# A graph and expert kernel: combining the first experts' rows, layer norm and the relational table in one stage instead of two

## Chip, cores and metric

The kernel runs on one core of a Trainium2 chip. The metric is the device time of one execution in microseconds (us), as the median of several runs. Engines are named as in the profile: PE (TensorE), DVE (VectorE), ACT (ScalarE), POOL (GpSimd), SP (SyncE).

## What is computed

3125 nodes with 256 features go through four residual layers. The change lies between the second and the third:

```python
x = x + gat(layernorm(x))
y = y_tok * (prb * kept)[:, None]              # row of the chosen expert, weighed
y = jnp.nan_to_num(y, nan=0.0, posinf=10000.0, neginf=-10000.0)
x = x + y
n = layernorm(x)
xt = jnp.einsum('ni,rio->rno', n, W0)          # 8 relations, 256 x 256 each
msg = jax.nn.relu(xt[edge_type, src] + b0)     # then summed by dst; second layer with W1
x = x + rgcn(n)
x = x + experts_top2(layernorm(x))
```

## The kernel before

The nodes are padded to NT = 25 tiles of P = 128 rows, and D = 256. The residual `g.X` stays in SBUF. The program is a chain of stages; `stage` gives each its semaphores and ends it with a barrier of all engines. Inside a stage each engine has its own program, written out in order, and waits on semaphores.

`combine_stage` with `which` = 0 ends the first expert layer. POOL issues 25 indirect DMAs (L1832), each of which gathers 128 rows of 1 KB from `slots_out` into `Z`, one per tile. DVE takes them in five groups of five tiles. For each group it waits for the five gathers, multiplies by the weight (L1846), makes the three replacements of `nan_to_num` with three masks and three predicated copies (L1849 to L1854), and adds to `X` (L1855). PE, ACT and SP do nothing.

`rgcn_table_stage` follows. SP loads `W0` (2 MB) and the bias. ACT rounds the weights to fp32r (`w_hi`, L1968) and DVE takes the rest (`w_lo`, L1942). `layernorm` then works on all 25 tiles on DVE: 25 statistics (L345), seven small operations, a square root on ACT, five small operations, and 25 normalisations into `Y` (L367). PE turns each tile (L1917), and ACT copies it to `ACC` (L1973). After all of it, POOL rounds a turned tile to `x_hi` (L1906), DVE takes the rest `x_lo` (L1949), and a loop of 25 steps begins. A step has R2 = 4 groups of six products of 512 columns (L1930) into four PSUM banks; for each group DVE adds the bias into `rows` (L1960) and ACT applies ReLU (L1978), and SP stores the tile's eight rows per node (1 MB) to `rel_table` (L1991). The products of a bank wait until its bias sum of the step before is done (`s_add`); the halves of `rows` and of `x_hi`/`x_lo` alternate.

`combine_stage` with `which` = 1 closes the kernel, with two rows per node and no replacements.

Of the kernel before, what the change touches and what calls it, by code (L numbers as in the profile page):

```python
# [1811 lines left out]
def combine_stage(nc, g, which):  # L1812

    pre = f"cb{which}_"
# [3 lines left out]
    with ExitStack() as ctx:  # L1818
        sb = lambda n, s, d=F32: ctx.enter_context(nc.sbuf_tensor(pre + n, s, d))
        bad = sb("bad", [P, GT, D], I32)  # L1820
        low = sb("low", [P, 3, D])
# [4 lines left out]
        filled = g.YB[0:NE * B0 if which == 0 else NB1 * B1, :]  # L1826

        @block.gpsimd
        def _(pool):
            for t in range(NT):  # L1830
                for k in range(which + 1):
                    pool.indirect_dma_start(rows[k][:, t, :], None, filled, bass.IndirectOffsetOnAxis(g.gslot[:, k, t:t + 1], axis=0)).then_inc(s_g[t // GT], 16)  # L1832

        @block.vector
        def _(dve):
            step = Steps(dve, s_dve)
            if which == 0:
                for j, v in enumerate((0.0, 1.0e4, -1.0e4)):
                    step(dve.memset(low[:, j, :], v))
            for q in range(NG):  # L1840
                dve.wait_ge(s_g[q], 16 * GT * (which + 1))
                sl = slice(q * GT, (q + 1) * GT)
                x = g.X[:, sl, :]
                for k in range(which + 1):
                    r = rows[k][:, sl, :]
                    step(dve.tensor_tensor(r, r, bcast(g.wgt[:, k, sl], 2, D), ALU.mult))  # L1846
                    if which == 0:

                        step(dve.tensor_tensor(bad[:], r, r, ALU.not_equal))  # L1849
                        step(dve.copy_predicated(r, bad[:], bcast(low[:, 0, :], 1, GT)))  # L1850
                        step(dve.tensor_scalar(bad[:], r, 3.4028234e38, None, ALU.is_gt))
                        step(dve.copy_predicated(r, bad[:], bcast(low[:, 1, :], 1, GT)))
                        step(dve.tensor_scalar(bad[:], r, -3.4028234e38, None, ALU.is_lt))
                        step(dve.copy_predicated(r, bad[:], bcast(low[:, 2, :], 1, GT)))  # L1854
                    step(dve.tensor_tensor(x, x, r, ALU.add))  # L1855
                dve.sem_inc(s_x, 1)

        @block.sync
        def _(sp):
            if which == 1:  # L1860
                for q in range(NG):

                    sp.wait_ge(s_x, q + 1)
                    full = GT if q < NG - 1 else GT - 1
                    sp.dma_start(g.out[q * GT * P:(q * GT + full) * P, :].rearrange("(t p) d -> p t d", p=P), g.X[:, q * GT:q * GT + full, :]).then_inc(s_out, 16)
                sp.dma_start(g.out[(NT - 1) * P:N, :], g.X[0:LAST, NT - 1, :]).then_inc(s_out, 16)
                sp.wait_ge(s_out, 16 * (NG + 1))


def rgcn_table_stage(nc, g):  # L1870
# [3 lines left out]
    pre = "rg_"  # L1874
    W, bias = g.rW0, g.rb0
    R2 = NREL // 2
    with ExitStack() as ctx:
# [4 lines left out]
        ps_t = [ctx.enter_context(nc.psum_tensor(f"{pre}t{k}", [P, 512], F32)) for k in range(4)]  # L1882
        ps = [ctx.enter_context(nc.psum_tensor(f"{pre}p{k}", [P, 512], F32)) for k in range(4)]
        s_ld = g.sem(pre + "load"); s_dve = g.sem(pre + "dve"); s_var = g.sem(pre + "var"); s_sq = g.sem(pre + "sqrt")
        s_ln = g.sem(pre + "ln"); s_tr = g.sem(pre + "tr"); s_T = g.sem(pre + "T")
        s_xs = g.sem(pre + "xs"); s_mm = g.sem(pre + "mm"); s_add = g.sem(pre + "add"); s_relu = g.sem(pre + "relu")
        s_turn = g.sem(pre + "turn"); s_whi = g.sem(pre + "w_hi"); s_wlo = g.sem(pre + "w_lo"); s_xl = g.sem(pre + "x_lo")
        s_st = [g.sem(f"{pre}st{k}") for k in range(2)]
        block = ctx.enter_context(nc.Block())

        def rounds(eng, body):

            with eng.Fori(0, NT // 2) as i:
                body(i * 2, i, 0)
                body(i * 2 + 1, i, 1)
            body(NT - 1, NT // 2, 0)

        @block.gpsimd
        def _(pool):
            pool.wait_ge(s_T, NT)  # L1900

            def stage(t, i, par):

                pool.wait_ge(s_mm, t * R2 + R2)
                pool.sem_inc(s_turn, 1)
                pool.tensor_copy(x_hi[:, par], g.ACC[:, :, bass.ds(t * P, P)]).then_inc(s_xs, 1)  # L1906

            rounds(pool, stage)
# [207 lines left out]
```

## Time and profile before

| | us |
|---|---|
| median of 3 runs | 3048.46 (3046.3 to 3048.89) |
| the profiled execution | 3047.59 |
| its span in the trace | 3045.8 |
| first gather of the first combination starts | 1042.49 |
| last addition to X ends | 1106.55 |
| first product of the table starts | 1145.78 |
| last ReLU of the table ends | 1284.86 |
| first work of the stage behind it (ACT, L1125) | 1289.96 |

Start times count from the span's start. The two stages in question fill the stretch from 1041.9 to 1290. Over the whole span PE is busy 56%, DVE 49%, POOL 46%, ACT 30%. A group's mean duration includes the time in which an operation overlaps the next on the same engine, so on ACT and PE the distance between two starts is shorter than a duration.

### The profile page before, as it was taken

How to read it: one execution, taken by the hardware profiler on the slowest of the kernel's cores; microseconds unless marked ns; L12 is line 12 of the kernel's file. 1: busy time of each engine (PE TensorE's matmuls, PEld its weight loads, DVE VectorE, ACT ScalarE, POOL GpSimd, SP SyncE). 2: the span in 40 equal slices, each digit the busy share in tenths (PEclk: the TensorE clock that was granted, in tenths of full speed). 3: DMA queues.
4: the chain of work that ended last, by engine and by line, in shares of the span. 5: the costliest groups of instructions: out<-in, count | busy, mean ns of one | idle time of the engine just before them, and what ended most of it. 6: DMA issues, size and time to landing. Idle time of an engine off the chain costs nothing. (4 is left out here: it accounts for less than half of the span.)

```text
span 3045.8 us, 36918 instructions
## 1 busy us (share of the span) xinstructions
PE 1694.8 (56%) x9758; PEld 1179.7 (39%) x9758; DVE 1497.3 (49%) x4319; ACT 923.2 (30%) x2300; POOL 1399.1 (46%) x1479
## 2 busy tenths in 40 slices
PE   3466666662299509836565663333333506898970
PEld 2233333332288507713333331001100405888860
DVE  4466666658166585523333332222122615787863
ACT  1333333331055314411111111000000105777750
POOL 0577777720300220077777765777777050000016
PEclk9655555555599859958877775555555557999995
DMA  3344444421143114544555543333333415545544
GB/s 108 101 111 110 111 111 110 110 80 56 74 160 135 45 50 165 188 129 146 160 161 159 155 148 109 105 105 106 105 105 105 143 79 193 186 173 176 196 141 121
DMA packets 246374, 383.32 MB, mean 126 GB/s; under 512 B 48348, under 2 KB 188178, under 8 KB 245897
## 3 DMA queue, kind: packets, MB, share of 16 engines
q0 software_dynamic: 70704, 196.84, 22.1%
q1 hardware_dynamic: 175464, 184.22, 17.9%
q8 instruction: 71, 1.16, 0.2%
q14 instruction: 135, 1.11, 0.1%
HBM read 285.37 MB, written 96.18 MB: 125 GB/s over the span
## 5 line engine op out<-in xcount | busy, mean ns | idle before, releaser
L1089 POOL DMA_INDIRECT ep_ring<-rel_table,relI x832 | 789.5, 949 | 301.8 <-issue 298.8
L1247 DVE TENSOR_TENSOR ACC<-ACC,ep_B 128x64 f32 x832 | 184.8, 222 | 755.2 <-PE ep_B L1194 657.7
L712 POOL DMA_INDIRECT ga_ring<-h_table,srcI x416 | 406.7, 978 | 220.9 <-issue 220.9
L1184 PE MATMUL ep_A<-ep_ring,ep_hot 128*32 128x256 f32 x1664 | 199.2, 565 | 520.4 <-DMA ep_ring<-rel_table,relI 427.5
L1136 ACT ACTIVATE ep_part<-ep_A 128x256 f32<-128x256 f32 x208 | 79.7, 383 | 881.5 <-PE ep_A L1184 881.5
L1184 PEld LDWEIGHTS ep_A<-ep_ring,ep_hot 128*32 128x32 f32 x1664 | 41.0, 132 | 589.6 <-DMA ep_ring<-rel_table,relI 439.8
L1672 PE MATMUL ex_py<-ex_w_lo,ex_h_hi 128*128 128x256 f32 x720 | 213.5, 297 | 16.1 <-DVE ex_h_lo L1791 15.3
L1672 PE MATMUL ex_ph<-ex_x_lo,ex_w_hi 128*128 128x256 f32 (+1 forms) x592 | 188.3, 318 | 32.3 <-ACT ex_h_hi L1737 23.5
L1736 ACT ACTIVATE ex_hT<-ex_ph,ex_b1c 128x256 f32<-128x256 f32 (+1 forms) x296 | 154.3, 521 | 171.2 <-PE ex_ph L1674 170.4
L1673 PE MATMUL ex_py<-ex_w_hi,ex_h_lo 128*128 128x256 f32 x720 | 204.4, 284 | 0.0
L1674 PE MATMUL ex_py<-ex_w_hi,ex_h_hi 128*128 128x256 f32 x720 | 204.3, 284 | 0.0
L1791 DVE TENSOR_TENSOR ex_h_lo<-ex_hT,ex_h_hi 128x256 fp32r<-128x256 f32 (+1 forms) x296 | 142.3, 481 | 105.6 <-ACT ex_h_hi L1737 105.0
L1673 PE MATMUL ex_ph<-ex_x_hi,ex_w_lo 128*128 128x256 f32 (+1 forms) x592 | 184.3, 311 | 0.0
L1674 PE MATMUL ex_ph<-ex_x_hi,ex_w_hi 128*128 128x256 f32 (+1 forms) x592 | 183.5, 310 | 0.0
L1638 POOL DMA_DIRECT2D slots_out<-Y x19 | 13.8, 725 | 343.0 <-DVE Y L1802 329.7
L856 PE MATMUL ga_A<-ga_ring,ga_hot 128*32 128x264 f32 x832 | 115.3, 648 | 76.1 <-DVE ga_ring L945 73.0
L1194 PE MATMUL ep_B<-ident,ep_part 128*128 128x128 f32 x416 | 121.4, 388 | 58.7 <-ACT ep_part L1136 58.2
L1737 ACT ACTIVATE ex_h_hi<-ex_ph,ex_b1c 128x256 fp32r<-128x256 f32 (+1 forms) x296 | 153.9, 520 | 0.0
L1672 PEld LDWEIGHTS ex_py<-ex_w_lo,ex_h_hi 128*128 128x128 f32 x720 | 138.3, 192 | 29.7 <-DVE ex_h_lo L1791 27.9
L1673 PEld LDWEIGHTS ex_py<-ex_w_hi,ex_h_lo 128*128 128x128 f32 x720 | 138.6, 193 | 1.6
L1674 PEld LDWEIGHTS ex_py<-ex_w_hi,ex_h_hi 128*128 128x128 f32 x720 | 138.4, 192 | 0.0
L1638 POOL DMA_DIRECT2D slots_out<-Z x18 | 13.0, 723 | 271.5 <-DVE Z L1802 271.5
(348 smaller groups left out, 4113.2 us busy)
## 6 DMA issues: line engine op xcount, KB each, us to landing
Y<-in_L_ffn_W SPq DMA_DIRECT2D x30, 1024.0 KB
Z<-in_L_ffn_W SPq DMA_DIRECT2D x30, 1024.0 KB
rel_table<-rg_rows SPq DMA_DIRECT2D x25, 1024.0 KB
rel_table<-Z SPq DMA_DIRECT2D x25, 1024.0 KB
ep_ring<-rel_table,relI POOLq DMA_INDIRECT x832, 2.8
slots_in<-zrow SPq DMA_DIRECT2D x6, 2048.0 KB, 13.3
Y<-in_L_ffn_w SPq DMA_DIRECT2D x8, 1024.0 KB
Z<-in_L_ffn_w SPq DMA_DIRECT2D x8, 1024.0 KB
```

The source lines that it names most:

```text
L712: pool.indirect_dma_start(ring[:, k, :], None, g.Htab, bass.IndirectOffsetOnAxis(g.srcI[:, tile:tile + 1], axis=0)).then_inc(s_g[k // CK], 16)
L856: ins = nc.tensor.matmul(ps_A[k % 2][j * WIN:(j + 1) * WIN, 0:HROW], hot[:, s, t, :], ring[:, s * CK + t, :], start=True, stop=True)
L1089: pool.indirect_dma_start(ring[:, k, :], None, table, bass.IndirectOffsetOnAxis(g.relI[:, tile:tile + 1], axis=0)).then_inc(s_g[k // 4], 16)
L1184: ins = nc.tensor.matmul(ps_A[k % 2][j * WIN:(j + 1) * WIN, 0:D], hot[:, s, 4 * k + j, :], ring[:, s * CK + 4 * k + j, :], start=True, sto ...
L1194: ins = nc.tensor.transpose(ps_B[k % 2][:, j * P:(j + 1) * P], part[:, k % 2, j * P:(j + 1) * P], g.ident[:])
L1247: dve.tensor_tensor(acc, acc, b[:, :, j * WIN:(j + 1) * WIN], ALU.add).then_inc(s_acc, 1)
L1672: nc.tensor.matmul(out, left[0], right[1], start=first, stop=False)
L1673: nc.tensor.matmul(out, left[1], right[0], start=False, stop=False)
L1674: return nc.tensor.matmul(out, left[0], right[0], start=False, stop=last)
L1736: nc.scalar.activation(hT[:, c % 2, :], ps_h[c % 2][:, 0:B], func, bias=bias).then_inc(s_act, 1)
L1737: nc.scalar.activation(h_hi[:, c, :], ps_h[c % 2][:, 0:B], func, bias=bias).then_inc(s_hh, 1)
L1791: dve.tensor_tensor(h_lo[:, c, :], hT[:, c % 2, :], h_hi[:, c, :], ALU.subtract).then_inc(s_hl, 1)
```

## The change

Both stages become one, `combine_table_stage`. The tiles are split in six groups by `CUTS`: 2, 3, 5, 5, 5 and 5 tiles.

- POOL issues the same 25 gathers first, each with a semaphore of its own. Then, group by group, it works out what stands in place of infinite values: two `tensor_scalar` operations with a comparison and a multiplication, and one sum (L1928 to L1931).
- ACT weighs each tile in `Z` (`weigh`), and normalises each tile with scale and bias (`normal`, into `Y`). It also rounds each turned tile from PSUM to `x_hi` (`high`), so that the copy to `ACC` and the rounding on POOL are gone. ReLU and `w_hi` stay on it.
- DVE has a chain of 16 operations plus one statistic per tile for each group: the mask by `r * 0 != 0`, one predicated copy, the addition to `X`, the statistics and the small operations. The whole chain of group 0 stands ahead of the loop; that of group q+1 is spread over the bias sums of group q by `due`, which weighs every operation with a length and has all of it done before the group's last step.
- PE turns tile t+1 behind the first six products of step t.
- SP issues the loads of `W0` at the stage's start.
- The loops with register counters are written out. The closing stage keeps its work.

```diff
-def combine_stage(nc, g, which):
+def combine_stage(nc, g):
...
-def rgcn_table_stage(nc, g):
+def combine_table_stage(nc, g):
...
+    CUTS = (0, 2, 5, 10, 15, 20, NT)
+    NG = len(CUTS) - 1
...
+        bad = sb("bad", [P, 5, D], I32)
+        high_in = sb("high_in", [P, 5, D]); low_in = sb("low_in", [P, 5, D])
+        off = sb("off", [P, NT])
+        ps_t = [ctx.enter_context(nc.psum_tensor(f"ct_t{k}", [P, 512], F32)) for k in range(2)]
+        ps = [ctx.enter_context(nc.psum_tensor(f"ct_p{k}", [P, 512], F32)) for k in range(R2)]
...
+        def ops(q):
+            return 16 + CUTS[q + 1] - CUTS[q]
+        def due(q, j, slot):
+            if q + 1 == NG:
+                return 0
+            n, m = CUTS[q + 1] - CUTS[q], CUTS[q + 2] - CUTS[q + 1]
+            sizes = [3 * m, 5 * m, 5 * m] + [6] * m + [3] * 13
+            done = 0
+            while done < len(sizes) and sum(sizes[:done]) * 5 * (n - 1) < sum(sizes) * (5 * j + slot + 1):
+                done += 1
+            return done
...
         @block.gpsimd
         def _(pool):
+            for t in range(NT):
+                pool.indirect_dma_start(g.Z[:, t, :], None, g.YB[0:NE * B0, :], bass.IndirectOffsetOnAxis(g.gslot[:, 0, t:t + 1], axis=0)).then_inc(s_g[t], 16)
+            for q in range(NG):
+                r = g.Z[:, CUTS[q]:CUTS[q + 1], :]
+                n = CUTS[q + 1] - CUTS[q]
+                pool.wait_ge(s_wr, CUTS[q + 1])
+                if q > 0:
+                    pool.wait_ge(s_used, q)
+                pool.tensor_scalar(high_in[:, 0:n], r, 3.4028234e38, 1.0e4, ALU.is_gt, ALU.mult).then_inc(s_inf, 1)
+                pool.tensor_scalar(low_in[:, 0:n], r, -3.4028234e38, -1.0e4, ALU.is_lt, ALU.mult).then_inc(s_inf, 1)
+                pool.wait_ge(s_inf, 2 * q + 2)
+                pool.tensor_tensor(low_in[:, 0:n], low_in[:, 0:n], high_in[:, 0:n], ALU.add).then_inc(s_rep, 1)
+        @block.scalar
+        def _(act):
+            def weigh(q):
+                for t in range(CUTS[q], CUTS[q + 1]):
+                    act.wait_ge(s_g[t], 16)
+                    nc.scalar.activation(g.Z[:, t, :], g.Z[:, t, :], ACT.Copy, scale=g.wgt[:, 0, t:t + 1]).then_inc(s_wr, 1)
+            def root(q):
+                act.wait_ge(s_var, q + 1)
+                sl = slice(CUTS[q], CUTS[q + 1])
+                nc.scalar.activation(g.ln_s[:, sl], g.ln_var[:, sl], ACT.Sqrt).then_inc(s_sq, 1)
+            def normal(q):
+                act.wait_ge(s_nr, q + 1)
+                for t in range(CUTS[q], CUTS[q + 1]):
+                    nc.scalar.activation(g.Y[:, t, :], g.X[:, t, :], ACT.Identity, bias=off[:, t:t + 1], scale=g.ln_r[:, t:t + 1]).then_inc(s_ln, 1)
+            def high(t):
+                act.wait_ge(s_tr, t + 1)
+                nc.scalar.activation(x_hi[:, t % 2], ps_t[t % 2][:, 0:D].rearrange("p (k n) -> p k n", k=KD), ACT.Copy).then_inc(s_xh, 1)
+            weigh(0)
+            weigh(1)
+            root(0)
+            normal(0)
+            act.wait_ge(s_ld, 48)
+            for k in range(KD):
+                nc.scalar.activation(w_hi[:, k], w[:, k], ACT.Copy).then_inc(s_whi, 1)
+            high(0)
+            for q in range(NG):
+                for t in range(CUTS[q], CUTS[q + 1]):
+                    for r in range(R2):
+                        act.wait_ge(s_bias, t * R2 + r + 1)
+                        nc.scalar.activation(rows[:, t % 2, r, :], rows[:, t % 2, r, :], ACT.Relu).then_inc(s_relu, 1)
+                        if q + 1 < NG and (t - CUTS[q], r) == rooted(q):
+                            root(q + 1)
+                        if r == 0 and t + 1 < NT:
+                            high(t + 1)
+                    if t == CUTS[q] and q + 2 < NG:
+                        weigh(q + 2)
+                    if q + 1 < NG and t == CUTS[q + 1] - 2:
+                        normal(q + 1)
         @block.tensor
         def _(pe):
+            def turn(t):
+                pe.wait_ge(s_ln, t + 1)
+                if t >= 2:
+                    pe.wait_ge(s_xl, t - 1)
+                for k in range(KD):
+                    ins = nc.tensor.transpose(ps_t[t % 2][:, k * P:(k + 1) * P], g.Y[:, t, k * P:(k + 1) * P], g.ident[:])
+                ins.then_inc(s_tr, 1)
+            turn(0)
+            pe.wait_ge(s_wlo, KD)
             for t in range(NT):
                 pe.wait_ge(s_xl, t + 1)
                 for r in range(R2):
+                    if t > 0:
+                        pe.wait_ge(s_bias, (t - 1) * R2 + r + 1)
                     for k in range(KD):
                         for x, m in ((x_lo, w_hi), (x_hi, w_lo), (x_hi, w_hi)):
+                            ins = nc.tensor.matmul(ps[r][:], x[:, t % 2, k, :], m[:, k, 2 * r:2 * r + 2, :].rearrange("p r d -> p (r d)"),
                                                    start=(k == 0 and x is x_lo), stop=(k == KD - 1 and m is w_hi and x is x_hi))
                     ins.then_inc(s_mm, 1)
+                    if r == 0 and t + 1 < NT:
+                        turn(t + 1)
         @block.vector
...
+            def chain(q, k):
+                a, b = CUTS[q], CUTS[q + 1]
+                n = b - a
+                sl = slice(a, b)
+                r, x, hole = g.Z[:, sl, :], g.X[:, sl, :], bad[:, 0:n, :]
+                st, mean, var, rs, t1, t2 = g.ln_st[:, sl, :], g.ln_mean[:, sl], g.ln_var[:, sl], g.ln_r[:, sl], g.ln_t1[:, sl], g.ln_t2[:, sl]
+                m = k - 3 - n
+                dve.wait_ge(s_ch, link.n)
+                if k == 0:
+                    dve.wait_ge(s_wr, b)
+                    ins = dve.tensor_scalar(hole, r, 0.0, 0.0, ALU.mult, ALU.not_equal)
+                elif k == 1:
+                    dve.wait_ge(s_rep, q + 1)
+                    ins = dve.copy_predicated(r, hole, low_in[:, 0:n, :])
+                elif k == 2:
+                    dve.sem_inc(s_used, 1)
+                    ins = dve.tensor_tensor(x, x, r, ALU.add)
+                elif m < 0:
+                    ins = nc.vector.bn_stats(g.ln_st[:, a + k - 3, :], g.X[:, a + k - 3, :])
...
+                elif m == 7:
+                    dve.wait_ge(s_sq, q + 1)
+                    ins = dve.reciprocal(rs, g.ln_s[:, sl])
...
+                else:
+                    ins = dve.scalar_tensor_tensor(off[:, sl], mean, -1.0, rs, ALU.mult, ALU.mult)
+                ins.then_inc(s_ch, 1)
+                link.n += 1
+                if m == 6:
+                    dve.wait_ge(s_ch, link.n)
+                    dve.sem_inc(s_var, 1)
+                if k == ops(q) - 1:
+                    dve.wait_ge(s_ch, link.n)
+                    dve.sem_inc(s_nr, 1)
+            def lower(t):
+                dve.wait_ge(s_xh, t + 1)
+                dve.tensor_tensor(x_lo[:, t % 2], ps_t[t % 2][:, 0:D].rearrange("p (k n) -> p k n", k=KD), x_hi[:, t % 2], ALU.subtract).then_inc(s_xl, 1)
+            for k in range(ops(0)):
+                chain(0, k)
             for k in range(KD):
                 dve.wait_ge(s_whi, k + 1)
                 dve.tensor_tensor(w_lo[:, k], w[:, k], w_hi[:, k], ALU.subtract).then_inc(s_wlo, 1)
+            dve.wait_ge(s_ld, 48)
+            lower(0)
+            for q in range(NG):
+                done = 0
+                for t in range(CUTS[q], CUTS[q + 1]):
+                    for slot in range(5):
+                        if slot == 2:
+                            if t + 1 < NT:
+                                lower(t + 1)
+                        else:
+                            r = slot if slot < 2 else slot - 1
+                            if r == 0 and t >= 2:
+                                dve.wait_ge(s_st[t % 2], 16 * (t // 2))
+                            dve.wait_ge(s_mm, t * R2 + r + 1)
+                            nc.vector.tensor_tensor(rows[:, t % 2, r, :], ps[r][:], b2[:].rearrange("p r d -> p (r d)"), ALU.add).then_inc(s_bias, 1)
+                        while done < due(q, t - CUTS[q], slot):
+                            chain(q + 1, done)
+                            done += 1
...
-            stage(nc, g, combine_stage, 0)
+            stage(nc, g, combine_table_stage)
...
-            with nc.sbuf_tensor("Y2", [P, NT, D], F32) as g.Y:
-                stage(nc, g, rgcn_table_stage)
...
-        stage(nc, g, combine_stage, 1)
+        stage(nc, g, combine_stage)
```

On POOL, at the place of the first combination, before (first piece) and now (second piece). L1832 and L1920 are the gathers, L1906 is the rounding to `x_hi`, L1928 to L1931 are the replacements; the counts of the new rows are of elements per partition, 256 to a tile.

```order
L1828 UNCONDITIONAL_BRANCH
L1832 DMA Z<-slots_out,gslot 128x256 x25
L1818 UNCONDITIONAL_BRANCH
L100 ISA
L1898 UNCONDITIONAL_BRANCH
```

```order
+L1920 DMA Z<-slots_out,gslot 128x256 x25
+L1928 ISA
+L1928 TENSOR_SCALAR ct_high_in<-Z 128x512
+L1929 TENSOR_SCALAR ct_low_in<-Z 128x512
+L1931 TENSOR_TENSOR ct_low_in<-ct_low_in,ct_high_in 128x512
+L1928 TENSOR_SCALAR ct_high_in<-Z 128x768
```

All 25 gathers stand ahead of the first replacement in POOL's queue.

On DVE, from the end of the weights' low part on: the first step of the new loop. L2084 is a bias sum, L2063 is `x_lo` of the next tile, and the rest is the chain of group 1 (tiles 2 to 4).

```order
L2069 TENSOR_TENSOR ct_w_lo<-ct_w,ct_w_hi 128x2048 x2
L2063 TENSOR_TENSOR ct_x_lo<-ct_t,ct_x_hi 128x256
L2084 TENSOR_TENSOR ct_rows<-ct_p,ct_b 128x512
L2016 TENSOR_SCALAR ct_bad<-Z 128x768
L2019 COPY_PREDICATED Z<-ct_bad,ct_low_in 128x768
L2084 TENSOR_TENSOR ct_rows<-ct_p,ct_b 128x512
L2022 TENSOR_TENSOR X<-X,Z 128x768
L2063 TENSOR_TENSOR ct_x_lo<-ct_t,ct_x_hi 128x256
L2024 BN_STATS ln_st<-X 128x6 x3
L2026 TENSOR_TENSOR ln_mean<-ln_st 128x3
L2084 TENSOR_TENSOR ct_rows<-ct_p,ct_b 128x512
```

The whole chain of three tiles lies within this one step, where before a step held four bias sums and one `x_lo`.

On ACT, the same step and the beginning of the next. L1966 is a ReLU, L1952 rounds the next turned tile, L1943 is the square root, L1938 weighs a tile, L1948 normalises one.

```order
L1966 ACTIVATE ct_rows<-ct_rows 128x512
L1952 ACTIVATE ct_x_hi<-ct_t 128x256
L1966 ACTIVATE ct_rows<-ct_rows 128x512 x2
L1943 ACTIVATE ln_s<-ln_var 128x3
L1966 ACTIVATE ct_rows<-ct_rows 128x512
L1938 ACTIVATE Z<-Z,wgt 128x256 x5
L1948 ACTIVATE Y<-X,ct_off,ln_r 128x256 x3
L1966 ACTIVATE ct_rows<-ct_rows 128x512
L1952 ACTIVATE ct_x_hi<-ct_t 128x256
```

The weighing of group 2 stands ahead of the normalisation of group 1, and both stand between the ReLUs of step 0 and step 1.

## Rows read from the trace of the kernel before

**Rows 1.** The stretches: engines' busy us (instructions), granted clock, DMA share, GB/s

```profile
core 0: us, PE busy (x) PEld busy (x) DVE busy (x) ACT busy (x) POOL busy (x), PEclk, DMA share, GB/s
1041.90:1106.60 64.70, 0.00 (x0) 0.00 (x0) 55.12 (x43) 0.00 (x0) 35.07 (x25) 0.50 0.18 51
1106.60:1145.80 39.20, 8.21 (x51) 6.63 (x51) 24.08 (x66) 12.89 (x29) 0.74 (x2) 0.59 0.19 61
1145.80:1284.90 139.10, 137.67 (x600) 113.59 (x600) 79.03 (x124) 63.20 (x100) 9.21 (x23) 0.99 0.51 181
```

**Rows 2.** Timeline of DVE in the combination; columns: start us, us

```profile
1050.43 1.49 DVE L1846 TENSOR_TENSOR Z<-Z,wgt 128x1280 f32<-128x1280 f32 x1 [7.50 <-DMA Z<-slots_out,gslot]
1053.49 1.57 DVE L1850 COPY_PREDICATED Z<-cb_bad,cb_low 128x1280 f32<-128x1280 int32 x1
1055.10 0.83 DVE L1851 TENSOR_SCALAR cb_bad<-Z 128x1280 int32<-128x1280 f32 x1
...
1105.06 1.49 DVE L1855 TENSOR_TENSOR X<-X,Z 128x1280 f32<-128x1280 f32 x1
```

**Rows 3.** Timeline of POOL in the combination: the gathers

```profile
1042.49 1.03 POOL L1832 DMA_INDIRECT Z<-slots_out,gslot  x1 [5.11 <-PEq L1818]
...
1045.13 0.95 POOL L1832 DMA_INDIRECT Z<-slots_out,gslot  x1 [0.30 <-issue]
1046.39 0.94 POOL L1832 DMA_INDIRECT Z<-slots_out,gslot  x1 [0.30 <-issue]
...
1056.35 2.17 POOL L1832 DMA_INDIRECT Z<-slots_out,gslot  x1 [0.30 <-issue]
...
1083.63 1.25 POOL L1832 DMA_INDIRECT Z<-slots_out,gslot  x1 [0.31 <-issue]
```

**Rows 4.** Timeline of ACT and DVE ahead of the products

```profile
1116.81 3.71 ACT L1968 ACTIVATE rg_w_hi<-rg_w 128x2048 fp32r<-128x2048 f32 x2 [85.30 <-DMA rg_b<-in_L_gnn_b]
...
1118.83 4.50 DVE L1942 TENSOR_TENSOR rg_w_lo<-rg_w,rg_w_hi 128x2048 fp32r<-128x2048 f32 x2 [12.28 <-ACT rg_w_hi L1968]
1123.24 8.26 DVE L345 BATCH_NORM_STATS2 ln_st<-X  x25
1131.53 0.20 DVE L349 TENSOR_TENSOR ln_mean<-ln_st 128x25 f32<-128x25 f32 x1
...
1132.90 0.18 DVE L355 TENSOR_SCALAR ln_var<-ln_t 128x25 f32<-128x25 f32 x1
1133.43 0.32 DVE L358 RECIPROCAL ln_r<-ln_s 128x25 f32<-128x25 f32 x1 [0.35 <-ACT ln_s L1970]
...
1134.43 0.19 DVE L363 TENSOR_TENSOR ln_r<-ln_r,ln_t 128x25 f32<-128x25 f32 x1
```

**Rows 5.** Timeline where the first x_hi and x_lo are made, and two later steps

```profile
1144.52 0.74 POOL L1906 CAST rg_x_hi<-ACC 128x256 fp32r x2 [59.64 <-ACT ACC L1973]
1144.95 0.58 DVE L1949 TENSOR_TENSOR rg_x_lo<-ACC,rg_x_hi 128x256 fp32r<-128x256 f32 x1 [1.79 <-POOL rg_x_hi L1906]
1145.78 0.79 PE L1930 MATMUL rg_p<-rg_w_hi,rg_x_lo 128*128 128x512 f32 x1 [2.13 <-DVE rg_x_lo L1949]
...
1148.50 0.51 PE L1930 MATMUL rg_p<-rg_w_hi,rg_x_lo 128*128 128x512 f32 x1
...
1153.16 0.40 POOL L1906 CAST rg_x_hi<-ACC 128x256 fp32r x1 [7.91 <-PE rg_p L1930]
1153.72 0.42 DVE L1949 TENSOR_TENSOR rg_x_lo<-ACC,rg_x_hi 128x256 fp32r<-128x256 f32 x1
...
1159.17 0.42 DVE L1949 TENSOR_TENSOR rg_x_lo<-ACC,rg_x_hi 128x256 fp32r<-128x256 f32 x1
```

**Rows 6.** Groups by line in the table's loop: busy us, mean ns, idle before

```profile
L1960 DVE TENSOR_TENSOR rg_rows<-rg_p,rg_b 128x512 f32<-128x512 f32 x100 | 69.2, 692 | 57.6 <-PE rg_p L1930 57.6
L1978 ACT ACTIVATE rg_rows<-rg_rows 128x512 f32<-128x512 f32 x100 | 63.2, 632 | 77.6 <-DVE rg_rows L1960 77.6
```

**Rows 7.** Timeline of the second experts, PE: four transposes among products

```profile
2819.92 0.60 PE L1667 MATMUL ex_px<-ident,Y 128*128 128x128 f32 x4
2820.28 0.36 PE L1672 MATMUL ex_py<-ex_w_lo,ex_h_hi 128*128 128x256 f32 x1
```

**Rows 8.** Timeline of the second experts, ACT: two activations with operands per partition

```profile
2818.22 0.47 ACT L1736 ACTIVATE ex_hT<-ex_ph,ex_b1c 128x256 f32<-128x256 f32 x1 [2.14 <-PE ex_ph L1674]
2818.59 0.47 ACT L1737 ACTIVATE ex_h_hi<-ex_ph,ex_b1c 128x256 fp32r<-128x256 f32 x1
```

More of the change, by code:

```diff
@@ L1830, in _ @@
             for t in range(NT):
-                for k in range(which + 1):
+                for k in range(2):
                     pool.indirect_dma_start(rows[k][:, t, :], None, filled, bass.IndirectOffsetOnAxis(g.gslot[:, k, t:t + 1], axis=0)).then_inc(s_g[t // GT], 16)
@@ new lines, in rooted, with _ @@
+        def rooted(q):
+            n = CUTS[q + 1] - CUTS[q]
+            var = 3 + CUTS[q + 2] - CUTS[q + 1] + 7
+            return next((j, (0, 1, 1, 2, 3)[slot]) for j in range(n) for slot in range(5) if due(q, j, slot) >= var)
+        @block.sync
+        def _(sp):
+            for k in range(KD):
+                sp.dma_start(w[:, k], g.rW0[:, k * P:(k + 1) * P, :].rearrange("r p o -> p r o")).then_inc(s_ld, 16)
+            sp.dma_start(b2[:], bcast(g.rb0, 0, 2).partition_broadcast(P)).then_inc(s_ld, 16)
+            table = g.Gtabs[0][0:ZERO_ROW, :].rearrange("(r n) d -> n r d", n=NP)
+            for t in range(NT):
+                sp.wait_ge(s_relu, t * R2 + R2)
+                sp.dma_start(table[t * P:(t + 1) * P, :, :], rows[:, t % 2].rearrange("p a (b d) -> p (a b) d", b=2)).then_inc(s_st[t % 2], 16)
+            sp.wait_ge(s_st[0], 16 * ((NT + 1) // 2))
+            sp.wait_ge(s_st[1], 16 * (NT // 2))
@@ L1898, in _ @@
         @block.gpsimd
         def _(pool):
[L1900 to L1908, printed above, removed]
+            for t in range(NT):
+                pool.indirect_dma_start(g.Z[:, t, :], None, g.YB[0:NE * B0, :], bass.IndirectOffsetOnAxis(g.gslot[:, 0, t:t + 1], axis=0)).then_inc(s_g[t], 16)
@@ L1942, in _ @@
                 dve.tensor_tensor(w_lo[:, k], w[:, k], w_hi[:, k], ALU.subtract).then_inc(s_wlo, 1)
-            layernorm(nc, g, dve, step, s_var, s_sq, 1, g.X, g.Y, s_ln)
-            dve.sem_inc(s_add, R2)
-            def low(t, par):
-                dve.wait_ge(s_xs, t + 1)
-                dve.tensor_tensor(x_lo[:, par], g.ACC[:, :, bass.ds(t * P, P)], x_hi[:, par], ALU.subtract).then_inc(s_xl, 1)
-            low(0, 0)
-            def add(t, i, par):
-                if not (par == 0 and isinstance(t, int)):
-                    low(t + 1, 1 - par)
-                dve.wait_ge(s_st[par], 16 * i + 16)
-                for r in range(R2):
-                    dve.wait_ge(s_mm, t * R2 + (r + 1 + 2 * R2))
-                    nc.vector.tensor_tensor(rows[:, par, r, :], ps[r][:], b2[:].rearrange("p r d -> p (r d)"), ALU.add).then_inc(s_add, 1)
@@ new lines, in _ @@
+            lower(0)
+            for q in range(NG):
+                done = 0
[13 more added lines that the diff above has]
+                            done += 1
```

125 lines of the change are left out of this document (41 added, 84 removed).

## Prediction

> **What bounds the kernel now.** I read the stretches first, then each engine's timeline in them, then the groups of the loop. The stretches show three parts that follow one another [rows 1]. In the combination (64.7 us) PE and ACT have no instruction and DVE is busy 55.1 us. In the 39.2 us behind it weights, layer norm and transposes come one after the other. In the table's loop (139.1 us) PE is busy 137.7 us, while DVE and ACT have 60 and 76 us to spare. A step of it takes 1159.17 - 1153.72 = 5.45 us [rows 5], 1.36 us for each of four groups of six products. So the first two parts are serial work of DVE, the third is PE's, and the question is how much of DVE's work fits beside the loop, and when the loop can start.
>
> **When the loop starts.** The gathers start 1.25 us apart where DVE is quiet, and take up to 2.17 us where it works; the last started at 1083.63 [rows 3]. POOL now has all 25 ahead of the first replacement, and DVE must wait for that before it can copy. So DVE's earliest step is set by POOL's queue: 1042.5 + 24 x 1.25 + 0.95 + 0.1 = 1073.6, or 1073.7 with a mask of DVE in between. The weighing on ACT, the loads of W0 and the mask lie beside this wait of 31 us, which now covers them, and cost nothing.
>
> Then, for two tiles:
> - POOL's replacements. The trace has no comparison on POOL. The nearest row is the cast of one tile, two in 0.74 us, 0.37 each [rows 5]. Ends: 0.2 us per tile, near DVE's 0.83 / 5 = 0.17 for a mask [rows 2], and 0.7, two casts. I take 0.35 for each comparison, as that row is on the same engine and reads one operand, and 0.55 for the sum, which reads two: 1.25 us a tile, 2.5 us and 0.2 for signals. 1076.4.
> - DVE's chain: copy 2 x 1.57/5, addition 2 x 1.49/5 [rows 2], statistics 2 x 8.26/25, seven small operations (1132.90 + 0.18 - 1131.53 = 1.55), root 0.35, five more 1133.43 to 1134.62 = 1.2, and the new `off` 0.22 [rows 4]: 5.2, with signals 5.3. 1081.7.
> - ACT's two normalisations: operations with operands per partition start 0.37 us apart [rows 8]: 0.8. 1082.5.
> - `w_hi` and `w_lo`, which now wait for these: from 1116.81 to 1118.83 + 4.50 = 6.5 [rows 4]. 1089.0.
> - `x_lo` and the first product 0.8 [rows 5]. 1089.8, in place of 1145.8: **-56.0 us**.
>
> **What the loop pays.**
> - Two transposes in each step but the last. Four of them among products move the next one by 2820.28 - 2819.92 = 0.36 us [rows 7], so 0.18, and 0.04 for the joint: 24 x 0.22 = **+5.3**.
> - The first step. DVE has 4 x 0.69 + 0.42 [rows 5, 6], 3.3 with signals, and the chain of three tiles, 3 x (0.17 + 0.32 + 0.30 + 0.33) + 13 x 0.22 + 0.35 = 6.6: 10 us. Its last six small operations run beside ACT, which needs 0.6 for the last ReLU, 1.9 for five weighings and 0.5 for the first normalisation. From the first product: 1.6 (a group of products and its signal) + 10.0 - 1.4 + 3.0 = 13.2 until PE may turn tile 2, where PE itself needs 5 x 1.36 + 0.2 = 7.0: **+6.2**.
> - Group 1 with the chain of five tiles in two steps: DVE 2 x 3.35 + 5 x 1.12 + 2.9 + 0.35 = 15.6, PE 11.3; 4.3, and 1.5 for ReLU, normalisation and transposes behind it: **+5.8**.
> - Groups 2 to 4. Here DVE has 5 x 3.35 + 8.9 = 25.7 us of work in PE's 28.3, and fits. But the five normalisations, 1.9 us on ACT, stand ahead of the next step's ReLU and `x_hi`: 1.6 each: **+4.8**.
> - The clock. The loop begins at a granted clock of 0.5 (1.2 GHz): its first six products take 1148.50 - 1145.78 = 2.7 us, where later ones take 1.36 [rows 5]; the loop as a whole shows 0.99 (2.4 GHz) [rows 1]. The start pays this in both versions. That the two idle times of 5 to 6 us above let it fall again is an assumption; no row of this loop has such a wait. Ends: 0 and 1.4 for each of the five waits, 7. I take the two long ones: 2 x 1.4 = **+2.8**.
> - POOL against DVE. The first `x_lo` started while the second cast ran, and took 0.58 us instead of 0.42 [rows 5]. Both read SBUF, and `x_lo` has two operands there. I take it that such a DVE operation waits until POOL's ends. It meets the chain of group 0, whose small operations start while POOL is at group 1's replacements (3 x 1.25 = 3.8, less 0.8 of statistics): +3.0. And it meets the small operations of group 2's chain, beside group 3's replacements (6.3, less two gaps and the first operation that slips through): +4.8. The replacements of groups 4 and 5 fall on statistics and bias sums, which have one SBUF operand. Ends: 0 and 6.3 + 3.8. **+7.8**.
>
> The Trainium skill has this in "SBUF — State Buffer", section "Who interferes with whom": a DVE instruction with two SBUF inputs contends with a GpSimd instruction that reads SBUF, and the second to issue blocks until the first ends. The row agrees in kind and shows a delay of 0.16 us. The rule speaks against this change, since the addition and most small operations have two such inputs; by it the sum is the one below, without it 7.8 us lower.
>
> The end of the stage stays: one last store and one barrier, 5.1 us. The barrier and loads saved between the stages are in the 56.0 already. The second pass over edges and all later stages keep their work: 0. Sum: -56.0 + 5.3 + 6.2 + 5.8 + 4.8 + 2.8 + 7.8 = **-23.3 us**. The profiled execution took 3047.59, which makes 3024.3; it lies 0.9 below the median of 3048.46, from which I get 3025.2.
>
> **Rivals.**
> 1. *POOL does not hold DVE up.* For it: the small operations take 0.2 us, and the one disturbed operation lost only 0.16. Against it: gathers grew from 0.95 to 2.17 us beside DVE [rows 3], so the two engines do share something. The 7.8 go, which gives 3017.4. If the clock stays up in the two idle times as well, 3014.6.
> 2. *DVE's chain does not fit into PE's steps.* The margin in groups 2 to 4 is 28.3 - 25.7 = 2.6 us over 21 chain operations, 0.12 us each. Inside the layer norm they follow one another in 0.03, but in the loop each stands behind a bias sum that waits for PE. With d more for each, the start pays 18d, the first step 19d, group 1 21d, and groups 2 to 4 each 21d - 2.6. At d = 0.25 that is 4.5 + 4.8 + 5.3 + 8.0 = 22.6: 3047.8, no change. At d = 0.4 it is 40.6: 3065.8.
> 3. *POOL becomes the bound: slower.* The place is the copy of group 2 in step 2: its replacements can only start when ACT has weighed its five tiles behind step 0, about 10 us ahead of that copy. By the price above they take 6.3 us. If a tile's three operations cost c us instead of 1.25, the start moves by 2(c - 1.25) and this copy waits 5c - 10. With blocking, c = 2.8 gives: start +3.1, group 0's small operations +4.6, this copy +4.0, group 2's small operations +7.8, and in groups 2 and 3 replacements of 14 us now reach the small operations, about +6 each: 31.5, so 3056.7. The sign turns at about c = 2.4. Without blocking the start and the copy alone pay, and it turns only near c = 5: 7.5 + 15, and as much again where 5c nears the 28.3 us of a group. Against it: the cast row would have to be far too cheap a guide.
>
> **How the numbers follow.** Forecast 0.45; rival 1, 0.32; rival 2, 0.09; rival 3, 0.08; 0.06 for anything between forecast and no change. A measurement of this kernel can tell about 0.2%, 6 us, from no change. Faster by more: the forecast and rival 1 whole, 0.05 of rival 2 (d under 0.18) and 0.05 of the rest, 0.87. Within: 0.03 of rival 2, 0.02 of rival 3, 0.01 of the rest, 0.06. Slower: 0.06 of rival 3, 0.01 of rival 2, 0.07. The range runs from 3013 (rival 1 without the clock's drops, POOL at 0.2 us a tile for each operation: 3014.6 - 1.6) to 3042 (d = 0.2, or c near 2.2 with blocking).
>
> **What would show it.** In the new profile the last gather starts near 1072.5 and the first replacement near 1073.7; the first product starts at 1090 to 1093; steps within groups of five are 5.67 us apart; PE idles some 6 us ahead of tile 2's transposes and 4 to 9 ahead of tile 5's, each followed by slow products; the last ReLU ends near 1261. Small DVE operations of over 1 us beside POOL's would show the blocking. Wrong would be: a first product after 1100, replacements of five tiles over 10 us, or steps above 6 us throughout.

## The result, and the profile after

| | before | changed |
|---|---|---|
| median, us | 3048.68 (6 runs, 3046.3 to 3050.41) | 3036.03 (6 runs, 3033.63 to 3039.6) |
| profiled execution, us | 3047.59 | 3033.63 |
| its span, us | 3045.8 | 3031.8 |

The ratio is 0.9961 with a 95% interval of 0.9948 to 0.9974: faster, by 12.7 us in the medians, which is small, but clear of no change. A second measurement of the same kernel (e12, below) gave 0.9957, 0.9944 to 0.9971. The forecast was 3025.2, a gain of 23.3 us; the time lies in its range, and the gain is about half the size.

What stands ahead of the stage differs by some us from execution to execution (the first gather begins between 1040.85 and 1045.21 in the traces here), so all distances here count from the first gather, which begins at 1042.49 before and 1041.61 in the changed kernel. The first product moved from 103.3 to 50.6 us behind it, and the last ReLU from 242.4 to 227.1. So the stage is 15.3 us shorter: 52.7 are won ahead of the loop, and the loop pays back 37.4. The stretches, in the columns of [rows 1]:

```profile
1041.00:1092.20 51.20, 0.70 (x3) 0.33 (x3) 10.14 (x21) 8.86 (x12) 36.78 (x31) 0.50 0.35 110
1092.20:1268.70 176.50, 151.30 (x648) 121.07 (x648) 124.63 (x227) 88.13 (x172) 48.46 (x12) 0.94 0.40 143
```

PE has 176.5 us for what took 139.1, at a mean clock of 0.94. Its idle times in the loop stand in its timeline:

```profile
1106.59 0.46 PE L1983 MATMUL ct_t<-ident,Y 128*128 128x128 f32 x2 [5.00 <-ACT Y L1948]
1106.79 0.69 PE L1995 MATMUL ct_p<-ct_w_hi,ct_x_lo 128*128 128x512 f32 x1
1107.27 0.63 PE L1995 MATMUL ct_p<-ct_w_lo,ct_x_hi 128*128 128x512 f32 x1
...
1120.78 0.79 PE L1995 MATMUL ct_p<-ct_w_hi,ct_x_lo 128*128 128x512 f32 x1 [2.36 <-DVE ct_x_lo L2063]
...
1141.02 0.48 PE L1983 MATMUL ct_t<-ident,Y 128*128 128x128 f32 x1 [11.43 <-ACT Y L1948]
...
1173.90 0.44 PE L1983 MATMUL ct_t<-ident,Y 128*128 128x128 f32 x2 [1.36 <-ACT Y L1948]
```

The waits of 5.00 and 11.43 us, ahead of tile 2's and tile 5's transposes, end with ACT's normalisation (L1948). Ahead of tile 5 that waits for the end of DVE's chain. Ahead of tile 2 it waits for ACT itself, which still weighs five tiles when the chain's last operation is done:

```profile
1103.95 2.09 ACT L1938 ACTIVATE Z<-Z,wgt 128x256 f32<-128x256 f32 x5
1104.30 0.16 DVE L2051 SCALAR_TENSOR_TENSOR ct_off<-ln_mean,ln_r 128x3 f32<-128x3 f32 x1
1105.95 1.57 ACT L1948 ACTIVATE Y<-X,ct_off,ln_r 128x256 f32<-128x256 f32 x3
```

The first products behind the waits of 5.00, 2.36 and 11.43 take 0.63 us and start 0.43 apart, at the lower clock (a granted 0.50 from 1120.70 to 1123.50 and from 1141.00 to 1144.00). What held the chain of group 2 up stands in the timelines of POOL (first piece) and DVE (second piece) over the same stretch:

```profile
1126.08 4.53 POOL L1928 TENSOR_SCALAR ct_high_in<-Z 128x1280 f32<-128x1280 f32 x1 [7.33 <-ACT Z L1938]
1130.69 4.54 POOL L1929 TENSOR_SCALAR ct_low_in<-Z 128x1280 f32<-128x1280 f32 x1
1135.31 2.88 POOL L1931 TENSOR_TENSOR ct_low_in<-ct_low_in,ct_high_in 128x1280 f32<-128x1280 f32 x1
```

```profile
1127.27 2.69 DVE L2026 TENSOR_TENSOR ln_mean<-ln_st 128x5 f32<-128x5 f32 x1
1129.99 0.64 DVE L2028 TENSOR_SCALAR ln_mean<-ln_mean 128x5 f32<-128x5 f32 x1
1130.66 0.17 DVE L2030 TENSOR_TENSOR ln_t<-ln_st 128x5 f32<-128x5 f32 x1
1130.87 3.71 DVE L2032 TENSOR_TENSOR ln_t<-ln_t 128x5 f32<-128x5 f32 x1
1134.61 0.17 DVE L2034 TENSOR_TENSOR ln_t<-ln_st 128x5 f32<-128x5 f32 x1
1134.69 0.68 DVE L2084 TENSOR_TENSOR ct_rows<-ct_p,ct_b 128x512 f32<-128x512 f32 x1
1135.29 0.15 DVE L2036 SCALAR_TENSOR_TENSOR ln_t<-ln_t 128x5 f32<-128x5 f32 x1
1135.48 2.74 DVE L2038 TENSOR_SCALAR ln_var<-ln_t 128x5 f32<-128x5 f32 x1
```

Four operations on five columns, 0.2 us each when alone, take 9.8 us, and each ends with an operation of POOL's or up to 0.65 us ahead of its end. A comparison on POOL takes 4.53 us for five tiles, 0.91 a tile, and the sum 2.9 to 3.4: 2.4 us a tile in all. At the start the same work stands between the last gather and DVE's copy:

```profile
1072.86 1.96 POOL L1928 TENSOR_SCALAR ct_high_in<-Z 128x512 f32<-128x512 f32 x1 [0.15 <-issue]
1074.90 1.94 POOL L1929 TENSOR_SCALAR ct_low_in<-Z 128x512 f32<-128x512 f32 x1
1076.92 1.26 POOL L1931 TENSOR_TENSOR ct_low_in<-ct_low_in,ct_high_in 128x512 f32<-128x512 f32 x1
```

Group 0's small operations, two columns wide, then run beside POOL's first comparison for group 1. Only two of them are longer than the 0.16 or 0.17 us of the others, L2038 here and L2043 behind it (0.29 us):

```profile
1079.23 3.25 POOL L1928 TENSOR_SCALAR ct_high_in<-Z 128x768 f32<-128x768 f32 x1 [1.05 <-DVEq L2021]
1080.81 0.16 DVE L2026 TENSOR_TENSOR ln_mean<-ln_st 128x2 f32<-128x2 f32 x1
1081.40 0.16 DVE L2032 TENSOR_TENSOR ln_t<-ln_t 128x2 f32<-128x2 f32 x1
1081.99 0.52 DVE L2038 TENSOR_SCALAR ln_var<-ln_t 128x2 f32<-128x2 f32 x1
```

### The profile page after: what moved, and what is told of

It is laid out like the page before. It is cut to its first block and busy times, and to the rows that moved or that the text cites. A ratio compares the mean times of both kernels' runs of the same rounds, so it can differ in the third digit from the quotient of the medians.

```text
span 3031.8 us, 36250 instructions
## 1 busy us (share of the span) xinstructions
PE 1701.9 (56%) x9758; PEld 1180.2 (39%) x9758; DVE 1472.6 (49%) x4335; ACT 944.8 (31%) x2355; POOL 1439.9 (47%) x1472
## 3 DMA queue, kind: packets, MB, share of 16 engines
q8 instruction: 76, 1.25, 0.2%
```

## The experiments

Distances are again from the first gather: to the first product, then to the last ReLU. Ratios are to the kernel before, measured on the same chip.

| run | ratio (95%) | median | first product | last ReLU | loop |
|---|---|---|---|---|---|
| changed kernel | 0.9961 (0.9948 to 0.9974) | 3036.03 | 50.6 | 227.1 | 176.5 |
| e1 no replacements | 0.9901 (0.9885 to 0.9918) | 3017.57 | 45.8 | 208.0 | 162.2 |
| e2 POOL held | 0.9942 (0.9926 to 0.9959) | 3029.99 | 50.7 | 222.1 | 171.4 |
| e3 weights first | 0.9954 (0.9938 to 0.9971) | 3035.2 | 47.5 | 223.4 | 175.9 |
| e4 replacements on DVE | 0.9849 (0.9833 to 0.9865) | 3001.52 | 24.1 | 192.6 | 168.5 |
| e5 gathers between | 0.989 (0.9874 to 0.9907) | 3014.65 | 27.5 | 205.3 | 177.9 |
| e6 one operation | 0.9945 (0.9929 to 0.9962) | 3030.99 | 51.2 | 221.0 | 169.8 |
| e7 even groups, on DVE | 0.9814 (0.9798 to 0.9831) | 2991.03 | 33.2 | 186.1 | 152.9 |
| e8 order, on DVE | 0.9845 (0.9829 to 0.9862) | 2999.58 | 21.9 | 190.3 | 168.4 |
| e9 even groups, on POOL | 0.9931 (0.9915 to 0.9948) | 3028.83 | 69.3 | 225.0 | 155.7 |
| e10 even and order, on DVE | 0.9793 (0.9777 to 0.981) | 2985.32 | 29.0 | 182.0 | 153.0 |
| e11 three first, on DVE | 0.9799 (0.9782 to 0.9815) | 2988.26 | 23.0 | 185.4 | 162.4 |
| e12 changed kernel again | 0.9957 (0.9944 to 0.9971) | 3039.2 | 50.6 | 228.1 | 177.4 |

**e1.** What POOL's replacements cost in all. This kernel leaves them out. (Of each edit only the lines that carry it are shown, and `...` stands for what is left out of a line.)

```diff
-                pool.tensor_scalar(high_in[:, 0:n], r, ...)
-                pool.tensor_scalar(low_in[:, 0:n], r, ...)
-                pool.wait_ge(s_inf, 2 * q + 2)
-                pool.tensor_tensor(low_in[:, 0:n], low_in[:, 0:n], high_in[:, 0:n], ALU.add).then_inc(s_rep, 1)
+                if q == 0:
+                    pool.memset(low_in[:], 0.0).then_inc(s_inf, 1)
+                    pool.wait_ge(s_inf, 1)
+                pool.sem_inc(s_rep, 1)
```

> Left out: the replacements for infinite values (POOL only signals, and the masked places get zero from one memset); the wait for POOL's 25 gathers stays. Theory A (POOL's replacements cost 2.4 us a tile and block DVE's operations with two SBUF operands): the first product comes some 5 us earlier than the changed kernel's 1092.2, PE's 11.4 us idle time ahead of tile 5's transposes falls to about 4, small DVE operations all take 0.2 us, the last ReLU ends near 1255 instead of 1268.7, and the time is about 3022. Theory B (DVE's chain does not fit between the bias sums, whatever POOL does): only the start's 5 us are won, the idle times stay, about 3031.

The stage is 19.1 us shorter, 4.8 ahead of the loop and 14.3 in it, and the median 3017.57. The wait ahead of tile 5 fell from 11.43 to 3.04 us. The first wait stayed (5.01), so that one is DVE's and ACT's own. Theory A holds, and more was won than expected: the last ReLU ends at 208.0, where 1255 meant about 213, and the time is 3017.57 instead of 3022.

**e2.** Blocking alone: POOL does the same work at another time.

```diff
                 if q > 0:
                     pool.wait_ge(s_used, q)
+                    pool.wait_ge(s_nr, q)
```

> POOL starts the replacements of group q only when the chain of group q-1 is complete, so that they do not run beside its small operations; POOL's work is the same. Theory A (blocking costs most): the small operations of group 2's chain take 0.2 us instead of up to 3.7, the idle time ahead of tile 5's transposes falls from 11.4 to about 4 us; against it each later copy waits about 2 us for POOL, which has 12 us of work in two steps. Net about -8: 3028. Theory B (POOL's price alone costs, blocking is small): nothing won, and the later copies wait: 3036 to 3042.

The small operations of group 2's chain in its timeline, which answer to the four above:

```profile
1127.56 0.16 DVE L2027 TENSOR_TENSOR ln_mean<-ln_st 128x5 f32<-128x5 f32 x1
1127.75 0.17 DVE L2029 TENSOR_SCALAR ln_mean<-ln_mean 128x5 f32<-128x5 f32 x1
1127.96 0.17 DVE L2031 TENSOR_TENSOR ln_t<-ln_st 128x5 f32<-128x5 f32 x1
1128.16 0.17 DVE L2033 TENSOR_TENSOR ln_t<-ln_t 128x5 f32<-128x5 f32 x1
```

All take 0.16 or 0.17 us, and the wait ahead of tile 5 is 2.46 us. Against the 9 us won there, one later step in each group is 7.5 to 8.8 us long, where the copy, and once the mask too (2.49 us instead of 0.82), now waits for POOL. In all the stage is 5.0 us shorter. Theory A holds in its mechanism, at 3029.99 instead of 3028. A wait was added, and the kernel became faster: the four runs (3027.56 to 3031.23) all lie below the changed kernel's, though the intervals of the two ratios overlap.

**e3.** `w_hi` goes behind `weigh(1)` on ACT, and `w_lo` behind `chain(0, 0)` on DVE.

> w_hi and w_lo are made while DVE and ACT wait for POOL's gathers, instead of behind the first normalisation. Theory A: the first product moves from 1092.2 to about 1087, and all behind it as much: 3031. Rival: the first step is bound by DVE's chain and POOL's replacements of group 1 (which end at 1087.2), so that the copy of group 1 waits and half of it is lost: 3033.5.

The first product comes 3.1 us earlier, the stage ends 3.7 earlier, and the median (3035.2) cannot be told from the changed kernel's. From the first transposes to the first product it now takes 1.8 us instead of 7.2, so `w_hi` and `w_lo` were hidden, and 5.5 us were won. But `w_lo` now runs on DVE beside POOL's gathers, and two of these take 2.38 and 1.90 us instead of 0.95:

```profile
1057.43 4.49 DVE L2068 TENSOR_TENSOR ct_w_lo<-ct_w,ct_w_hi 128x2048 fp32r<-128x2048 f32 x2 [4.33 <-ACT ct_w_hi L1958]
1058.16 2.38 POOL L1920 DMA_INDIRECT Z<-slots_out,gslot  x1 [0.30 <-issue]
1060.85 1.90 POOL L1920 DMA_INDIRECT Z<-slots_out,gslot  x1 [0.30 <-issue]
```

The last gather starts 32.5 us behind the first instead of 30.2, and this gives 2.4 of the 5.5 us back. The rival, a copy of group 1 that waits for POOL, is not seen: from the first product to tile 2's transposes it takes 14.2 us, and 14.4 in the changed kernel.

**e4.** The replacements go to DVE, at the head of the chain; POOL only gathers.

```diff
-                if k == 0:
+                if k == -3:
                     dve.wait_ge(s_wr, b)
+                    ins = dve.tensor_scalar(high_in[:, 0:n], r, 3.4028234e38, 1.0e4, ALU.is_gt, ALU.mult)
+                elif k == -2:
+                    ins = dve.tensor_scalar(low_in[:, 0:n], r, -3.4028234e38, -1.0e4, ALU.is_lt, ALU.mult)
+                elif k == -1:
+                    ins = dve.tensor_tensor(low_in[:, 0:n], low_in[:, 0:n], high_in[:, 0:n], ALU.add)
+                elif k == 0:
                     ins = dve.tensor_scalar(hole, r, 0.0, 0.0, ALU.mult, ALU.not_equal)
```

> The two comparisons and the sum of the replacements run on DVE, at the head of each group's chain; POOL only gathers. Theory A (POOL's queue of 25 gathers sets the start, and POOL's price and blocking the stalls): the first product comes near 1067 instead of 1092.2, DVE's chain of five tiles is 3.3 us longer and goes past PE's steps by about 1 us in each group, 2 and 3 us in the first two; the last ReLU ends near 1241, the time is about 3008. Rival (the loop is bound by DVE): steps of groups of five take 6.3 us throughout, the last ReLU ends after 1255, 3022 or more.

The first product comes 24.1 us behind the first gather, as expected, the loop takes 168.5, and the time is 3001.52: 34.5 us below the changed kernel, more than the whole change had won. The last ReLU ends at 192.6, where 1241 meant about 199, so more was won than the expected 3008. The rival falls: later steps take 5.7 to 5.9 us, and only those at a group's head are longer.

**e5.** POOL issues five gathers ahead of each group's replacements.

```diff
-            for t in range(NT):
-                pool.indirect_dma_start(...)
             for q in range(NG):
+                gathers(5 * q, min(5 * q + 5, NT))
```

> POOL issues five gathers ahead of each of the first five groups' replacements, instead of all 25 ahead of the first; all else as in the changed kernel. Theory (POOL's queue of gathers sets the start): the first product comes 29 to 30 us behind the first gather instead of 50.6, the loop keeps its 176 us with the same idle times, and the time is about 3015. Rival (the start is bound by the landing of the gathers, the weights or DVE's chain, or the later gathers now come too late and the loop gives it back): the first product over 40 us behind the first gather, or the loop over 185 us; above 3025.

27.5 us to the first product, a loop of 177.9, 3014.65: the theory holds, with the start 2 us better than the expected 29 to 30. This order alone is worth 21 us. With e1 it splits what e4 won: POOL's queue of gathers 23 of the 26.5 us at the start, POOL's price and blocking the rest.

**e6.** The multiplication is left out of both comparisons (`None` in place of `1.0e4, ..., ALU.mult`).

> Left out: the multiplication in each of POOL's two comparisons (a mask of 1.0 takes the place of 10000), so that each has one operation instead of two on the same elements. If the second operation makes POOL's price, the comparison of five tiles falls from 4.53 to about 2.3 us, the blocked operations of DVE shrink with it, the first product comes 2 us earlier, the loop is about 7 us shorter, and the time is about 3027. If the price is one of reading and writing, it stays at 4.5 us and the time at 3036.

Neither of the two outcomes: a comparison of five tiles takes 3.45 us instead of 4.53, so the second operation is a quarter of the price, and the time is 3030.99. The group in its profile (busy us, mean ns):

```profile
L1928 POOL TENSOR_SCALAR ct_high_in<-Z 128x1280 f32<-128x1280 f32 x4 | 13.8, 3448 | 68.8 <-ACT Z L1938 68.8
```

**e7.** `CUTS = (0, 5, 10, 15, 20, NT)` in e4.

> As e4 (replacements on DVE), with five groups of five tiles in place of 2, 3, 5, 5, 5, 5. The first product should come 8.5 us later than in e4 (24.1 us behind the first gather there), and the two long idle times of the first steps (5.9 and 3.7 us, each followed by slow products) should be gone, so that the loop takes about 158 instead of 168.5 us: 2999, about equal. If the short first groups are what makes the stage fast, it is 3005 or more.

Again neither outcome: 2991.03. The first product is 9.1 us later, near the 8.5 worked out, but the loop falls by 15.6 us to 152.9, where I had 158. The short first groups cost 6.5 us of the stage in the trace and 10.5 in the medians.

**e8.** Three moves on ACT in e4: `w_hi` ahead of `root(0)`, `weigh(1)` behind `normal(0)`, `normal(q + 1)` ahead of `weigh(q + 2)`.

> As e4, with three moves on ACT's queue: w_hi ahead of the first square root, the weighing of group 1 behind the first normalisation, and at the first step the normalisation of group 1 ahead of the weighing of group 2. The first product should come 20.3 instead of 24.1 us behind the first gather, and the first idle time of the loop should fall from 5.9 to about 4 us: 2995 to 2996.

21.9 us to the first product, 2.2 of the 3.8 expected, since ACT had to wait for the weights until 10.3 us behind the first gather. The first wait in the loop stayed at 5.46: DVE's chain ended it, not ACT's order. 2999.58 against 3001.52 is within the scatter.

**e9.** The even groups in the changed kernel.

> The changed kernel with five groups of five tiles; replacements stay on POOL. If the short first groups pay only because POOL's replacements of the first group stand between its last gather and the first product (12 us for five tiles, 5.1 for two, and a chain of group 0 that POOL's next replacements block): the first product comes 67 to 70 us behind the first gather instead of 50.6, the loop takes about 163 instead of 176.5 us, and the time is about 3041, slower than the changed kernel. Rival (short groups hurt here as they did with the replacements on DVE, where five even groups were 10.5 us faster): 3026.

The first product comes at 69.3, as expected, but the loop takes 155.7 and not 163, and the time is 3028.83: not slower. The expectation had POOL's blocking stay where it was. With even groups the long wait is gone: no wait in the loop is over 1.37 us. POOL's first replacements in the loop start 12.5 us behind the first product, and the comparisons fall mostly on statistics and bias sums. Blocking itself did not go: in all it adds 16.2 us to DVE's small operations, 15.6 in the changed kernel. But nearly half of it now lies ahead of the first product, in group 0's chain, and in the loop two or three operations of each chain wait (0.6 and 2.4 to 2.6 us), with five steps to spread the chain over. **e12** asked how much of the 7 us to the changed kernel is real.

> The changed kernel itself, unaltered. In the trace, even groups (e9) are only 2 us shorter than the changed kernel from the first gather to the last ReLU (225.0 against 227.1), but the medians differ by 7 us (3028.8 against 3036.0), on different chips' runs. If the 7 us are real, this run gives 3036 again; if they are scatter between measurements, it gives 3031 to 3033, and the stage takes 227 us in both cases.

It gave 3039.2, with the kernel before at 3053.32 on the same chip, so the ratio is the measure: 0.9957 and 0.9961 for the changed kernel, 0.9931 for e9. The intervals still touch. That even groups are not slower is shown; whether they win 2 to 3 us, as the traces say, or 8 to 9, as the ratios do, stays open. The new trace shows one thing more. The wait ahead of tile 3's products, 2.36 us in the first trace, is 2.53 here, and the products behind it start 0.23 us apart, at the higher clock (a granted 1.00):

```profile
1122.19 0.50 PE L1995 MATMUL ct_p<-ct_w_hi,ct_x_lo 128*128 128x512 f32 x1 [2.53 <-DVE ct_x_lo L2063]
1122.53 0.40 PE L1995 MATMUL ct_p<-ct_w_lo,ct_x_hi 128*128 128x512 f32 x1
1122.76 0.40 PE L1995 MATMUL ct_p<-ct_w_hi,ct_x_hi 128*128 128x512 f32 x1
```

**e10 and e11.** The best of these, and groups of 3, 5, 6, 6 and 5 tiles.

> As e7 (even groups, replacements on DVE), with w_hi ahead of the first square root, the weighing of group 1 behind the first x_hi, and the normalisations ahead of a weighing. The first product should come 28.2 instead of 33.3 us behind the first gather, and the loop keep its 153 us: 2986.

> As e10, with groups of 3, 5, 6, 6 and 5 tiles. The first product should come 3.4 us earlier than in e10. DVE has (n - 1) x 2.35 us to spare in a group of n steps and needs 1.76 m + 3.3 us for a chain of m tiles: late by 7.4 us in the first group, 4.5 in the second, 2.1 in the third, against 2.7 in each of four in e10. Net about 0: 2986 to 2988. If it is the count of chains alone that costs, both are equal within 1 us; if a long idle time with slow products behind it costs more than its length, e11 is 2 to 4 us slower.

e10 is the fastest version: 2985.32, 50.7 us below the changed kernel. Its loop in the columns of [rows 1]:

```profile
1071.20:1224.30 153.10, 146.43 (x648) 117.74 (x648) 114.22 (x220) 84.53 (x163) 6.48 (x7) 0.98 0.49 171
```

PE is busy 146.4 of 153.1 us at a clock of 0.98, so this is again PE's loop. Its first product comes 29.0 us behind the first gather, near the 28.2 expected. e11 has its first product 6.0 us earlier and a loop 9.4 us longer, with waits of 3.65 and 2.50 us and slow products behind them, and ends 3.4 us later. In the medians it is 2.9 slower, within the scatter of the two.

## Why the prediction was right in direction and half off in size

By its own steps:
- **The start.** 50.3 us from the first gather to the first product were forecast with blocking, 50.6 measured. That is luck, two errors that cancel. POOL's three operations for two tiles took 5.3 us, not 2.7. And the blocking of group 0's chain cost about 0.5, not 3.0: the statistics and most small operations slipped by while POOL's first comparison, which itself had begun behind the addition, was under way. Two operations of the chain show blocking, 0.52 and 0.29 us among others of 0.16. Why these two-column operations slipped by and the five-column ones of group 2 did not stays open.
- **Transposes.** Steps take 5.71 us where nothing waits, against 5.45: 6.2 us instead of 5.3.
- **The first step.** From tile 1's transposes to tile 2's 11.71 us, 6.0 over a plain step, where I had 6.2. It is the one term that e1 left as it was.
- **Group 1 and the clock.** The three steps from tile 2 to tile 5 took 7.34, 9.58 and 17.51 us, 17.3 over three plain ones. The forecast had 12.0 for the same: 5.8 for the late chain, 1.4 for the clock behind the first long wait, 4.8 for the blocking. Without POOL's replacements (e1) the three are 6.4 over plain ones, near the 7.2 of the first two terms. So POOL's part was 11 us where 4.8 had been forecast. This is the step that failed, in its price: 1.25 us a tile for POOL's replacements, where they cost 2.4. The copy of group 2 waited for them (2.31 us), and blocking added 9.1 us to four small operations. Two of the prediction's own signs say the same: the wait ahead of tile 5 was to be 4 to 9 us and was 11.43, and replacements of five tiles over 10 us were to mean that it was wrong, and they took 12.1.
- **The clock** fell behind both long waits, as assumed. Behind the second the next step is 1.65 us over a plain one (2.87 in e12), where 1.4 had been taken. It fell behind the wait of 2.36 too, but not behind that of 2.53 in e12. This cost nothing in the sum: the three steps take 34.4 us here and 34.5 in e12.
- **Groups 2 to 4.** 7.9 us over plain steps against 6.2, 4.8 at the groups' heads and 1.4 of the clock. The heads cost 2.7, 2.6 and 0.7, where I had 1.6 each. With POOL's work longer, it reached the first small operations of the first two of these chains too (0.64 and 2.6 us), where I had said that it would not. Without it (e1) each head costs 0.7.
- **Blocking as such** was right for group 2's chain, and e2 shows it. The rule of the Trainium skill ("SBUF — State Buffer", section "Who interferes with whom"), by which a DVE operation with two SBUF inputs contends with a POOL operation that reads SBUF, is borne out by part of the rows above: bias sums with one SBUF operand kept their 0.68 us beside POOL's work, and two five-column operations with two such operands waited (2.69 and 3.71 us). The two `tensor_scalar` beside them read one operand and waited as well (0.64 and 2.74 us), and group 0's two-column operations with two operands did not wait.
- **Rival 3**, POOL as the bound, had its mechanism and its condition (a price near 2.4 us) come true, but its sum was wrong: it said that the gain would be gone there. It added up blocking for each chain in full, and most of POOL's 12 us a group fell on operations that it does not block. The measured price lies where this rival had no gain left, so that the time still fell into the range is in part luck.
- **Rival 2** is excluded: in e1 and e2 the small operations of group 2's chain followed one another with gaps of 0.03 to 0.04 us.

The stage in the trace won 15.3 us, the span 14.0 and the medians 12.7. Behind the stage the changed kernel took about 2 us longer in the one trace; nothing there was changed, and this stays within the scatter of 6 us between runs of one kernel.

What the prediction did not ask is whether the parts of the change pull the same way. Joining the stages was worth more than it showed. Against the kernel before, e10 wins 2.07%: it keeps the joined stage and takes the replacements off POOL and the short groups out.

## What to carry to other kernels

Work moved to an engine with time to spare is not free if that engine's queue holds something long ahead of it, or if the two share a way into memory: count the queue ahead of the moved work, and look at which operands the busy engine's operations read beside it. A price taken from a copy says little about a comparison on GpSimd; measure it with one instruction first. Short first groups start a pipeline sooner, but a chain with a fixed part that must fit into one or two steps costs that start again, and a long wait is paid a second time where slow products follow it (1.65 us behind that of 11.43). Work moved ahead to fill a wait can lengthen the wait, as `w_lo` beside the gathers did in e3.

## What the runs showed of the hardware

- GpSimd's `tensor_scalar` on 128x1280 f32 took 4.53 us with two operations and 3.45 with one, its `tensor_tensor` 2.9 to 3.4; VectorE does the same two-operation comparison in 0.82 us and the sum in 1.48 (e10). The form with one input is the dearer one on GpSimd.
- A VectorE operation with two SBUF inputs was released about 0.65 us ahead of the end of GpSimd's comparison (1129.96 against 1130.61, 1134.58 against 1135.23), a `tensor_scalar` only with it (1130.63; 1138.22 against the sum's 1138.19). Beside GpSimd's sum a VectorE `tensor_tensor` on five columns too was released only with its end (1168.96 against 1168.94). Operations on two columns ran beside a comparison in their usual 0.16 us.
- It goes both ways: in e9 a GpSimd comparison that started 0.1 us behind VectorE's addition took 5.80 us instead of 4.53.

```profile
1087.78 5.80 POOL L1928 TENSOR_SCALAR ct_high_in<-Z 128x1280 f32<-128x1280 f32 x1 [1.90 <-DVEq L2021]
```

```profile
1087.70 1.49 DVE L2022 TENSOR_TENSOR X<-X,Z 128x1280 f32<-128x1280 f32 x1
```

- GpSimd's issue of a gather took 2.38 and 1.90 us instead of 0.95 beside VectorE's subtraction of two SBUF operands (e3).
- TensorE's first products were at the lower clock behind every wait of 5 us and more in these traces, and behind the wait of 2.36 us in the changed kernel. In the same kernel measured again (e12) they were at the higher clock behind a wait of 2.53 us, and in both behind waits of 1.35 to 1.37 us.
